# Record loads from one queue, and three masks of a segment sum in one VectorE instruction

## The edit

`EARLY` goes from 2 to 1: ScalarE makes one mask of an item, VectorE three, and these three come from one tensor_tensor comparison of broadcast operands where before there was one tensor_scalar for each chunk. All record loads are issued by SyncE, and GpSimd has no work in the stage. TensorE begins with chunks 1 to 3 and ends with chunk 0.

```diff
-EARLY = 2
+EARLY = 1
...
                 s, k = c % SLOTS, i * SLOTS + c
-                if s % 2 == 0:
-                    e0 = sp.value_load(g.e0t[0:1, SRC, bass.ds(k, 1)], min_val=0, max_val=E)
-                    at_least(sp, s_sum, k - SLOTS + 1)
-                    sp.dma_start(rec[:, s, :, :], g.rec_d[bass.ds(e0, IT), :].rearrange("(p j) w -> p j w", p=P)).then_inc(rec_in[s], 16)
+                e0 = sp.value_load(g.e0t[0:1, SRC, bass.ds(k, 1)], min_val=0, max_val=E)
+                at_least(sp, s_sum, k - SLOTS + 1)
+                sp.dma_start(rec[:, s, :, :], g.rec_d[bass.ds(e0, IT), :].rearrange("(p j) w -> p j w", p=P)).then_inc(rec_in[s], 16)
...
-        @block.gpsimd
-        def _(pool):
-            def load(i, c):
-                s, k = c % SLOTS, i * SLOTS + c
-                if s % 2 == 1:
-                    e0 = pool.value_load(g.e0t[0:1, SRC, bass.ds(k, 1)], min_val=0, max_val=E)
-                    at_least(pool, s_sum, k - SLOTS + 1)
-                    pool.dma_start(rec[:, s, :, :], g.rec_d[bass.ds(e0, IT), :].rearrange("(p j) w -> p j w", p=P)).then_inc(rec_in[s], 16)
-
-            ahead(pool, load)
...
-                    for j in range(EARLY, CH):
-                        hot_j = nc.vector.tensor_scalar(hot[:, u, j, :], g.iota[:, 0:P], rel[:, u, j:j + 1], None, ALU.is_equal)
-                    hot_j.then_inc(s_hot_b, 1)
+                    nc.vector.tensor_tensor(hot[:, u, EARLY:CH, :], g.iota[:, 0:P].unsqueeze(1).to_broadcast([P, CH - EARLY, P]),
+                                            rel[:, u, EARLY:CH].unsqueeze(2).to_broadcast([P, CH - EARLY, P]), ALU.is_equal).then_inc(s_hot_b, 1)
```

## The program it belongs to

```python
edge_index = jnp.stack([src, dst])
x = _layernorm(x + _L0_gnn_ref(x, src, dst, W, a_left, a_right))   # attention: softmax over the edges of a dst
x = _layernorm(x + _L1_gnn_ref(x, edge_index, edge_attr_32, edge_attr_32_n2, Wm, bm, Wr, br))
# _L1_gnn_ref:
row, col = (edge_index[0], edge_index[1])
msg = jnp.concatenate([x[col], edge_attr, edge_t], axis=1)
agg = jax.ops.segment_sum(msg, row, num_segments=x.shape[0])
out = 0.5 * (agg @ Wm + bm) + (x @ Wr + br)
```

## The kernel as it stood

| | |
|---|---|
| time, median of 3 | 4900.89 us (4898.26 to 4910.34) |
| the profiled execution's own time | 4900.89 us |
| its span in the trace | 4899.1 us |
| mean granted TensorE clock | 0.772 |
| TensorE matmul busy | 3404.7 us, 69% |
| VectorE busy | 2875.6 us, 59% |
| ScalarE busy | 2656.9 us, 54% |
| GpSimd busy | 3320.1 us, 68% |
| software queue (GpSimd) | 276.30 MB, 19.9% of 16 DMA engines |
| hardware queue (SyncE) | 257.27 MB, 26.6% |

### Its profile

How to read it: one execution, slowest core, us unless ns; L and a number is a source line. 1 busy time by engine, 2 the same in 40 slices (tenths; PEclk the granted TensorE clock), 3 DMA queues, 4 the chain that set the end, 5 groups by cost and what they waited for, 6 DMA issues and landing times. The chain is left out here.

```text
span 4899.1 us, 148365 instructions
## 1 busy us (share of the span) xinstructions
PE 3404.7 (69%) x31371; PEld 3029.4 (62%) x31372; DVE 2875.6 (59%) x14689; ACT 2656.9 (54%) x6767; POOL 3320.1 (68%) x3528
## 2 busy tenths in 40 slices
PE   4767776676766666668766666666666666679996
PEld 3656665666656655556656655565556566668885
DVE  6666666676666666667644444444444444457777
ACT  2666666665555555556544434433333333369897
POOL 2777777777777777757777777777777777732221
PEclk7677667776676777768877778877777777789998
DMA  4222222222222222225566566655555556557675
GB/s 116 53 55 54 53 54 54 54 55 55 55 55 55 55 55 55 54 60 133 140 138 138 140 137 136 140 134 131 131 134 132 133 133 131 132 176 232 215 233 177
DMA packets 752063, 535.90 MB, mean 109 GB/s; under 512 B 553853, under 2 KB 567108, under 8 KB 751680
## 3 DMA queue, kind: packets, MB, share of 16 engines
q1 hardware_dynamic: 628832, 257.27, 26.6%
q0 software_dynamic: 122976, 276.30, 19.9%
HBM read 419.96 MB, written 115.07 MB: 109 GB/s over the span
## 5 line engine op out<-in xcount | busy, mean ns | idle before, releaser
L749 POOL DMA_INDIRECT records<-rec,to x1639 | 1624.8, 991 | 515.7 <-issue 459.6
L478 POOL DMA_INDIRECT rows<-node_table,meta x1639 | 1564.6, 955 | 520.4 <-issue 475.2
L845 PE MATMUL ps_g<-wm,feat 128*128 128x128 f32 x3624 | 1027.3, 374 | 0.0
L772 ACT ACTIVATE apart<-dsts,nid 128x512 bf16<-128x512 int32 x453 | 326.9, 722 | 1132.6 <-DMA feat<-feat_h 1132.5
L561 PE MATMUL ps_o<-rows,wgt 128*128 128x130 f32 x3624 | 766.4, 376 | 91.0 <-DVE wgt L652 83.7
L876 DVE TENSOR_SCALAR rel<-meta,b 128x4 f32<-128x4 int32 x453 | 123.5, 273 | 1122.3 <-DMA feat<-feat_h 1122.2
L844 PE MATMUL ps_g<-first,hot_t 128*128 x5436 | 751.9, 258 | 0.0
L845 PEld LDWEIGHTS ps_g<-wm,feat 128*128 128x128 f32 x3624 | 740.0, 253 | 0.0
L561 PEld LDWEIGHTS ps_o<-rows,wgt 128*128 128x128 f32 x3624 | 656.1, 270 | 111.1 <-DVE wgt L652 101.6
L543 PE MATMUL ps_x<-identb,rows 128*128 128x128 bf16 x3624 | 387.5, 271 | 484.9 <-DMA rows<-node_table,meta 454.7
L543 PEld LDWEIGHTS ps_x<-identb,rows 128*128 128x128 bf16 x3624 | 295.1, 123 | 561.0 <-DMA rows<-node_table,meta 519.4
(11 more groups left out here) (199 smaller groups left out, 6055.8 us busy)
## 6 DMA issues: line engine op xcount, KB each, us to landing
dsts<-dst_h SPq DMA_DIRECT2D x453, 256.0 KB
rec<-records SPq DMA_DIRECT2D x227, 258.0 KB, 3.1
rec<-records POOLq DMA_DIRECT2D x226, 258.0 KB, 3.1
feat<-feat_h SPq DMA_DIRECT2D x453, 128.0 KB
rows<-node_table,meta POOLq DMA_INDIRECT x1639
records<-rec,to POOLq DMA_INDIRECT x1639
meta<-meta_h SPq DMA_DIRECT2D x907, 4.0 KB
node_table<-second SPq DMA_DIRECT2D x1, 3275.0 KB, 20.8
```

Of the source, the lines that this page charges most:

```text
L478: pool.indirect_dma_start(out=rows[:, s, j, :], out_offset=None, in_=g.table_d, in_offset=bass.IndirectOffsetOnAxis(ap=meta[:, s, j, 0:1], ...
L749: pool.indirect_dma_start(out=g.rec_d, out_offset=bass.IndirectOffsetOnAxis(ap=to[:, s, j:j + 1], axis=0), in_=rec[:, s, j, :], in_offset= ...
L772: nc.scalar.activation(apart[:, :], dsts[:, c % SLOTS, :], ACT.Abs, bias=g.nid[:, bass.ds(k, 1)], scale=-1.0).then_inc(s_apart, 1)
L845: mm = nc.tensor.matmul(to_j, feat[:, s, j * P:(j + 1) * P], g.wm2[:, :], start=False, stop=True)
```

## Timing with the edit

The kernel now needs 1.1% more time.

| | before | after |
|---|---|---|
| time, median | 4901.5 us (4898.26 to 4910.34, 4 runs) | 4953.88 us (4952.24 to 4960.07, 4 runs) |
| ratio | | 1.0106 (95%: 1.0089 to 1.0124) |
| sum stage, first to last matmul start | 4332.4 to 4865.0, 532.6 us | 4338.1 to 4919.6, 581.5 us |
| VectorE waiting for records, without the wait before the first item | 25.9 us | 64.0 us (90.0 less 26.0) |
| TensorE idle, the wait before the first item included | 63.1 us (22.2 of it the start) | 133.1 us (26.6 of it the start) |

The kernel is 52 us slower by the medians, 55 us between the two profiled executions. Of these 55, 49 lie in the sum stage. The rest is that the stage starts 5.7 us later: over the kernels of this study, none of which changes anything ahead of the stage, it lies between 4332.4 and 4344.5 us.

The account below looks back on a forecast made before the run. The prediction took SyncE, issuing all record loads alone, as the limit: 453 / 12 x 14.4 = 544 us for the sum stage against 533, about 11 us more, so 4911 us, between 4870 and 4960.

Parts of the forecast that it names:

- SyncE alone becomes the limit, at 1.1 to 1.25 us an item: Sum stage, record loads: SyncE as only issuer delivers an item in 1.1 to 1.25 us, where TensorE needs 1.09.
- Twelve items then take 14.4 us with the turn of the loop, the stage 544 us: Sum stage: at SyncE's pace twelve items take about 14.4 us against 14.1; 453 items take 544 us against 533.
- GpSimd, when catching up, needs 1.31 us: Basis for SyncE's pace: GpSimd catching up needs 1.31 us a load, 0.54 of it the issue, against SyncE's 0.33.
- SyncE's first loads, 1.1 us apart: Basis for SyncE's pace: its first three record loads, which wait for nothing, start 1.1 us apart.
- One comparison of 384 columns takes about 550 ns, 0.07 us more an item: VectorE's new mask instruction: about 550 ns, where two mask instructions take 0.48 us together, so about 0.07 us more an item.
- TensorE is the floor at about 1.09 us an item, and does not wait for ScalarE, so relieving ScalarE gains nothing: Sum stage: TensorE, busy 492.0 us, is the floor; ScalarE losing one Abs step and half its Relu brings no gain.
- The new masks would fill 13.9 us in twelve items, where the old ones fill up to 13.2: VectorE in the sum stage: twelve items fill about 12.6 to 13.2 us with the loop's turn, and would fill 13.9.
- GpSimd's late loads are worth up to 25 us: Sum stage: GpSimd's late record loads, worth up to 25 us, vanish, but the gain is spent again on SyncE's pace.

## Afterwards

### Why the direction was right and the size too small

**The main cause.** The kernel is slower because SyncE alone issues a record load only every 1.24 us, where the stage had taken 1.18 us an item with two issuers; 0.65 us of the 1.24 is the load of the first record's number into a register. It is shown from both sides. With only the loads moved to SyncE and the masks as before, the kernel took 4949.5 us against 4900.3; with the full change, but the number computed in place of loaded, it took 4870.9 us, faster than before, with the same queue and the same bytes. 453 issues of 1.237 us and 37 turns of the loop of 0.55 us are 581 us; the stage took 581.5.

The trace has the register load in SyncE's queue as a TENSOR_LOAD of 0.27 us with register arithmetic and a check of the range about it, 0.65 us in all. At the start of the stage constant addresses are issued 0.47 us apart, loaded ones 1.11 us, and VectorE's register load every fourth item leaves a gap of 0.60 us. The Trainium skill, page "DMA: Bandwidth & Descriptors", section "Latency and other measured facts", puts the floor of a `tensor_load` at about 600 ns. In this trace that fits the whole sequence; the TENSOR_LOAD itself is recorded with 0.27 us.

The same page, section "Issuing engines are not separate DMA queues", says that issuing from several engines saves only the sequencer's time to initiate a DMA, "which is usually small relative to the DMA itself". The trace agrees for the DMA instruction, 0.33 us of the 2.9 us to landing. But what has to keep up with the stage is the whole step, register load included: 1.24 us an item, in a stage whose other engines need 1.0 to 1.1.

Point by point:

- *SyncE alone becomes the limit, at 1.1 to 1.25 us an item.* Right; the measured 1.24 lies at the upper end, and with the turn of the loop shared out it is 1.28.
- *Twelve items then take 14.4 us with the turn of the loop, the stage 544 us.* This is the step that failed in size. The 14.4 us are 1.20 us an item, turn included; measured are 12 x 1.237 + 0.55 = 15.4 us, and 581.5 for the stage. So 11 us were forecast and 52 came, and 4953.9 us lies near the upper end of the range of 4870 to 4960. Two readings pointed too low. GpSimd, when catching up, needs 1.31 us with an issue 0.21 us longer than SyncE's, and the difference gave 1.10. And SyncE's first loads, 1.1 us apart, are those where the item numbers are constants: inside the loop two more register instructions stand in its queue (51 and 33 ns), and the step is 0.13 to 0.15 us longer.
- *One comparison of 384 columns takes about 550 ns, 0.07 us more an item.* Right: 558 ns, where two tensor_scalar fill 0.48, and VectorE's undisturbed step went from 0.86 to 0.93 us. At 256 columns it is 425 ns, so 128 columns more cost 133 ns, one column 1.04 ns. The Trainium skill, page "VectorE: DVE Perf Modes", section "Why `tensor_tensor` can't do 2×_2P or 4×", says that the second tensor of a tensor_tensor takes the read port with which other instructions fetch two elements of one tensor at once. The trace agrees in that each column of the tensor_tensor costs about 1 ns; no run here shows what a column of a tensor_scalar costs.
- *TensorE is the floor at about 1.09 us an item, and does not wait for ScalarE, so relieving ScalarE gains nothing.* Wrong. TensorE needs at most 0.99 us. With two masks on ScalarE an item of matmuls is spread to 1.06 us: ScalarE works in stretches of 1.03 us an item without a gap, and in 327 of the 453 items of the kernel before TensorE's first matmul of ScalarE's masks starts 0.05 us after their Relu ends. The profile's list of waits does not show it for that kernel, as the records of the matmuls lie too close together. With two masks on ScalarE the items stayed at 1.06 us with either form of VectorE's instruction; with one mask there they fell to 0.99.
- *The new masks would fill 13.9 us in twelve items, where the old ones fill up to 13.2.* Where the loads are in time, twelve items took 13.25 us with the new masks and 13.20 with the old, and the kernel 4870.9 and 4871.3 us. TensorE gains what ScalarE no longer holds, and VectorE gives it back: TensorE then stops after every four items, to wait for VectorE. With SyncE as the limit the masks hardly show either: 4953.9 us for the full change, 4949.5 us for the loads alone. Only beside two issuers did they cost 21 us (4921.6 us against 4900.3), with records that land after 3.8 us in place of 3.1.
- *GpSimd's late loads are worth up to 25 us.* Of about the right size: with all loads by SyncE and none late the kernel took 4871.3 us, 29 us less than before. The change does remove that loss; SyncE's slower rate covers it: past the first item VectorE waits 64.0 us for records, where it was 25.9.

Open: why transfers land later with the new masks and two issuers. Computing the first records on both left the time at 4927.5 us (before, on that chip, 4909.8), so it is not the register load. The traces show that past the first item all late loads are GpSimd's: it issues 0.67 us after its slot comes free, SyncE 0.19, and both land after 3.8 to 3.9 us, against 3.0 with SyncE alone. No run changed one of the two by itself.

### What to carry to other kernels

Before loads are gathered on one engine, measure its whole step from one issue to the next inside the loop, register load, waits and turn of the loop included, and set it against the pace of the stage; the 0.33 us of the DMA instruction were a quarter of it here. More buffers should not help an issuer that is slower than its consumer: here the slots had been free for over 2 us when they were filled. No run tried it. A steady interval between issues, with the consumer waiting for DMAs and a landing time that has not grown (2.9 us here, 3.1 before), was the sign of an issuer-bound stage.

An engine that the list of waits hardly names can still set the pace. Here TensorE's waits name ScalarE in one run only (6.5 us of the weight loads', with VectorE's two masks in one instruction), yet in the kernel before seven of ten items are held by it. Look for an engine without gaps, and compare its ends with the starts behind them.

### What the hardware showed that was not expected

One hardware queue with one issuer carried 239 GB/s in transfers of 258 KB, more than the hardware and the software queue together before (223 GB/s over the stage).

With both issuers at work and the new masks, the same transfers took 3.8 to 3.9 us to land, and 3.0 us when SyncE issued them all at a higher rate.

GpSimd issues a load 0.66 to 0.67 us after its slot comes free, SyncE 0.17 to 0.19 us (medians, kernel before and the new masks with two issuers).
